# A vision tower in two loops: two groups of 32 images, each group's choice of features inside a loop

**Profile.** The page is one execution under the profiler, slowest core; times in us unless marked ns, Lnnn a source line. Parts: engine busy times, 40 slices in busy tenths (PEclk is TensorE's granted clock), DMA queues, the critical chain, the costliest instruction groups (busy, mean ns, idle before and its releaser), DMA issues.

```text
span 1279.1 us, 35708 instructions
## 1 busy us (share of the span) xinstructions
PE 1080.9 (85%) x12640; PEld 1008.6 (79%) x12640; DVE 958.3 (75%) x3118; ACT 781.5 (61%) x2300; POOL 806.4 (63%) x953
## 2 busy tenths in 40 slices
PE   0689999999999999997731139999999999999998
PEld 0588888888888888886611139999999999899998
DVE  2457887777787778777468977877878778787784
ACT  2367777777777777775337415555555555555554
POOL 3457777777777777773100047777777777777773
PEclk9889999999999999998655559999999999999999
DMA  6786777777777677740000025555555555555553
GB/s 132 174 189 161 176 186 171 172 185 175 172 174 187 169 175 185 175 129 7 1 1 1 0 65 165 167 168 171 166 169 167 169 167 170 172 163 169 168 168 112
DMA packets 167749, 185.25 MB, mean 145 GB/s; under 512 B 30795, under 2 KB 149046, under 8 KB 167574
## 3 DMA queue, kind: packets, MB, share of 16 engines
q1 hardware_dynamic: 142998, 107.47, 34.9%
q0 software_dynamic: 24576, 75.52, 20.3%
HBM read 158.93 MB, written 14.35 MB: 135 GB/s over the span
## 4 chain that ended last, share of the span: by engine, by line
issue 26%; POOL 25%; PE 14%; DVE 13%; ACT 10%; DMA 6%; SPq 3%; DVEq 0%; ACTq 0%; POOLq 0%
POOL arena L560 24%; DMA arena<-ffn_table,index 5%; DVE stats L793 3%; PE ps L1265 2%; PE ps L1228 2%; PE ps L1266 2%; SPq L405 1%; ACT hn L586 1%; PE ps L1231 1%; DVE fresh L865 1%; DVE tab_rows L917 1%; PE ps L1229 1%; PE ps L1230 1%; PE ps L1233 1%; DVE mv L804 1%
## 5 line engine op out<-in xcount | busy, mean ns | idle before, releaser
L560 POOL DMA_INDIRECT arena<-ffn_table,index x384 | 395.8, 1031 | 228.2 <-issue 222.1
L504 POOL TENSOR_TENSOR work<-arena,work 128x1568 f16<-128x1568 f32 x64 | 203.6, 3181 | 98.1 <-ACT work L595 98.1
L749 ACT ACTIVATE work<-ps 128x392 f16<-128x392 f32 x192 | 95.5, 497 | 191.7 <-PE ps L1234 151.1
L1428 PE MATMUL ps<-arena,work 128*98 128x192 f16 x768 | 189.4, 247 | 10.7 <-DVE work L1149 9.1
L1208 PE MATMUL ps<-wtok_h,work 128*98 128x192 f16 x768 | 192.6, 251 | 0.0
L1210 PE MATMUL ps<-wtok_h,work 128*98 128x192 f16 x768 | 192.6, 251 | 0.0
L1209 PE MATMUL ps<-wtok_l,work 128*98 128x192 f16 x768 | 192.6, 251 | 0.0
L1430 PE MATMUL ps<-arena,work 128*98 128x192 f16 x768 | 188.9, 246 | 0.0
L1429 PE MATMUL ps<-arena,work 128*98 128x192 f16 x768 | 188.9, 246 | 0.0
L741 ACT ACTIVATE work<-ps 128x768 f16<-128x768 f16 x192 | 148.7, 809 | 28.1 <-PE ps L1401 25.8
L1127 DVE TENSOR_TENSOR index<-groups_f,ps 32x6 uint32<-32x6 f32 x256 | 38.8, 151 | 101.4 <-DMA arena<-ffn_table,index 98.5
(11 more groups left out here) (229 smaller groups left out, 3607.4 us busy)
## 6 DMA issues: line engine op xcount, KB each, us to landing
arena<-in_x_dram SPq DMA_DIRECT2D x384, 196.0 KB, 3.9
work<-work SPq DMA_DIRECT2D x192, 49.0 KB, 2.0
out_dram<-fresh SPq DMA_DIRECT2D x64, 147.0 KB
arena<-ffn_table,index POOLq DMA_INDIRECT x384
ffn_table<-tab_rows SPq DMA_DIRECT2D x32, 144.0 KB, 4.2
wm_in<-in_L_ffn_w_mfc_dram SPq DMA_DIRECT2D x32, 72.0 KB, 3.4
wf_a<-in_L_ffn_w_proj_dram SPq DMA_DIRECT2D x32, 48.0 KB, 3.2
wf_b<-in_L_ffn_w_proj_dram SPq DMA_DIRECT2D x32, 24.0 KB, 3.1
```

Of the source, the lines that this page charges most:

```text
L504: pool.tensor_tensor(x_l[0:KX, p, :, :, :], by_pairs(p), x_h[0:KX, p, :, :, :], ALU.subtract).then_inc(x_l_ready, 1)
L560: pool.indirect_dma_start(gathered[g][:, s, :], None, table, bass.IndirectOffsetOnAxis(index[g % 2][:, s:s + 1], 0)).then_inc(rows_in[g], 16)
L1428: nc.tensor.matmul(o, hid_h[:, s, half], w_high, start=(s == 0), stop=False)
```

**Starting point.**

- time, median of 3 runs: 1282.36 us (1281.81 to 1283.94)
- the profiled execution's own time: 1280.94 us
- its span: 1279.1 us
- TensorE busy (matmul): 1080.9 us, 85%
- VectorE busy: 958.3 us, 75%
- ScalarE busy: 781.5 us, 61%
- GpSimd busy: 806.4 us, 63%
- DMA traffic: 185.25 MB, mean 145 GB/s
- last attention result added (`fresh`, L865): at 636.90 us
- first gather on GpSimd (L560): at 750.99 us

**Reference program.**

```python
h = layernorm(einsum('bnd,de->bne', patches(x), w_proj) + b_proj) * gamma + beta
h = h + attention(layernorm(h), w_qkv, w_proj, b_proj)      # per image
z = layernorm(h)
pooled = z.mean(axis=1)                                     # 64 x 192
ck = relu(pooled @ w1.T) @ w2.T                             # 64 x 3072 scores
mask = topk_mask(softmax(ck), 768)                          # ties: the lower index
h = h + relu(einsum('btd,fd->btf', z, w_mfc) * mask[:, None, :]) @ w_proj_ffn.T
```

**Modification.** The images form two groups of 32. The choice is cut into steps (`choose(g, k)`), one per image step. That of the first group runs in the first loop from step 40 on, that of the second in the second loop from its first step on. An image of a group lies on four partitions of 768 scores. A round counts 2 trial values (one on VectorE, one on ScalarE), and there are 20 rounds for each group. The attention results go to DRAM (`stream`, issued by ScalarE) and come back for the second loop through a ring of 8. Patches have three buffers instead of two, the results a ring of three, the normalised tokens two buffers. The attention result is computed one step later (lag 7, was 6), and the first loop has one step more to drain. The table is written in 24 chunks of 128 features, one in each of the steps 3 to 26. GpSimd's copy into `resid` is gone.

```diff
-    TRIALS = 4
-    ROUNDS = 7
+    GROUPS = 2
+    GB = B // GROUPS
+    QUARTERS = P // GB
+    FQ = F // QUARTERS
+    TRIALS = 2
+    HIGH_ROUNDS, LOW_ROUNDS = 9, 11
+    ROUNDS = HIGH_ROUNDS + LOW_ROUNDS
+    XBUF = 3
+    HRING = 8
+    FRING = 3
...
+    stream = nc.dram_tensor("stream", (B, HALF, 2 * E), F32, kind="Internal").ap()
-        resid = sb("resid", [P, 2 * B, E])
+        h1 = sb("h1", [P, HRING, 2, E])
...
-        LAG1 = 8
+        LAG1 = 9
+        SELECT_FROM = GB + LAG1 - 1
...
+            for m in range(HRING - 1):                     # SyncE, ahead of the second loop
+                load_back(m)
+            for m in range(B):
+                store(m)
+                if m + HRING - 1 < B:
+                    load_back(m + HRING - 1)
...
-                if on(8):
-                    copy_fresh(n - 8, p)                   # GpSimd
...
+            def keep_fresh(m):                             # ScalarE
+                act.wait_ge(resid_ready, m + 1)
+                act.dma_start(stream[m, :, :], summed(m).rearrange("p h e -> p (h e)")).then_inc(fresh_kept[m % FRING], 16)
+            def count_signs(g, r):
+                act.wait_ge(trial_ready, g * (ROUNDS + 2) + r + (1 if r < HIGH_ROUNDS else 2))
+                nc.scalar.activation(signs, key, ACT.Sign, bias=trials[:, 1:2], scale=-1.0,
+                                     accum_out=counts[:, 1:2]).then_inc(count_act, 1)
...
+            def count_below(g, r):                         # VectorE
+                dve.wait_ge(trial_ready, g * (ROUNDS + 2) + r + (1 if r < HIGH_ROUNDS else 2))
+                nc.vector.tensor_scalar(unread[0], key, trials[:, 0:1], 0.0, ALU.is_lt, ALU.add,
+                                        accum_out=counts[:, 0:1]).then_inc(count_ready, 1)
+            def choose(g, k):
+                if k == 0:
+                    shift_pooled(g)
+                if k == 1:
+                    rectify(g)
+                if k in (2, 3):
+                    keep_scores(g, k - 2)
+                if k == 3:
+                    top_of_quarter(g)
+                if k == 4:
+                    distances(g)
+                    start_search(LOW_ROUNDS - HIGH_ROUNDS)
+                if 5 <= k < 5 + HIGH_ROUNDS:
+                    narrow(g, k - 5)
+                if 4 <= k < 4 + HIGH_ROUNDS:
+                    count_below(g, k - 4)
+                if k == 4 + HIGH_ROUNDS:
+                    end_high(g)
+                if k == 5 + HIGH_ROUNDS:
+                    start_low(g)
+                if 6 + HIGH_ROUNDS <= k < 6 + ROUNDS:
+                    narrow(g, k - 6)
+                if 5 + HIGH_ROUNDS <= k < 5 + ROUNDS:
+                    count_below(g, k - 5)
+                if k == 5 + ROUNDS:
+                    tie_counts(g)
+                if k == 6 + ROUNDS:
+                    chosen(g)
+                if k == 7 + ROUNDS:
+                    number_slots(g)
+                if k in (8 + ROUNDS, 9 + ROUNDS):
+                    keep_slots(g, k - 8 - ROUNDS)
...
-                if on(6):
-                    attention_result(n - 6, p)
-                if on(7):
-                    add_attention(n - 7, 1 - p)
+                if on(7):
+                    attention_result(n - 7, 1 - p)
+                if on(8):
+                    add_attention(n - 8)
...
+                choose(0, n - SELECT_FROM)                 # last in VectorE's step of the first loop
...
                 if on(1):
-                    write_index(n - 1, (q - 1) % UN)
+                    write_index(n - 1)
+                choose(1, n)                               # second in VectorE's step of the second loop
                 if on(4):
                     low_hidden(n - 4)
```

More of the change, by code:

```diff
@@ L109, in vit_tower @@
             if 6 * E <= NG * B else None
-        w2T = [t[0:R, :, :].rearrange("p g b -> p (g b)").bitcast(F32) for t in (lo_T, hi_T)]
+        w2T = sb("w2T", [R, F])
         wtok_h = sb("wtok_h", [P, JM, E], F16)
@@ L121, in vit_tower @@
         wq_bl = sb("wq_bl", [P, 3 * E], F16)
[L123 to L126, removed]
+        split = sb("split", [P, 2 * XBUF * N * JH], F16)
+        x_h, x_l = (split[:, k * XBUF * N * JH:(k + 1) * XBUF * N * JH]
+                    .rearrange("p (u a t k) -> p u a t k", u=XBUF, t=N, k=2) for k in range(2))
+        planes = split[:, :].rearrange("p (k u a f) -> p k u a f", k=2, u=XBUF, a=JH // 2)
         wp_a = sb("wp_a", [P, E])
@@ L133, in vit_tower @@
         pair = sb("pair", [P, P])
-        swap = sb("swap", [P, P])
+        turns = [sb(f"turn{q}", [P, P]) for q in range(1, QUARTERS)]
         lower = sb("lower", [P, P])
@@ L236, in vit_tower @@
         weights_in = sem("weights_in")
-        x_in = [sem(f"x_in{p}") for p in range(2)]
+        x_in = [sem(f"x_in{p}") for p in range(XBUF)]
         embed_done = sem("embed_done")
@@ L244, in vit_tower @@
         ffn_ln_kept = sem("ffn_ln_kept")
-        fresh_copied = sem("fresh_copied")
+        fresh_kept = [sem(f"fresh_kept{f}") for f in range(FRING)]
+        back_in = [sem(f"back_in{r}") for r in range(HRING)]
         shift_done = sem("shift_done")
@@ L286, in vit_tower @@
         slots_ready = sem("slots_ready")
-        cross_done = sem("cross_done")
+        scores_kept = sem("scores_kept")
+        turned_done = sem("turned_done")
+        fewer_done = sem("fewer_done")
+        exp_done = sem("exp_done")
+        tie_total_done = sem("tie_total_done")
+        before_done = sem("before_done")
         trial_ready = sem("trial_ready")
@@ L299, in vit_tower @@
         x_h_ready = sem("x_h_ready")
-        x_moved = [sem(f"x_moved{p}") for p in range(2)]
+        x_moved = [sem(f"x_moved{p}") for p in range(XBUF)]
         x_l_ready = sem("x_l_ready")
@@ L304, in vit_tower @@
         hid_h_ready = sem("hid_h_ready")
-        tab_in = sem("tab_in")
+        tab_in = [sem(f"tab_in{c}") for c in range(2)]
         tabT_done = sem("tabT_done")
@@ L308, in vit_tower @@
         tab_ready = sem("tab_ready")
-        tab_out = sem("tab_out")
+        tab_out = [sem(f"tab_out{c}") for c in range(2)]
         slotT_done = sem("slotT_done")
-        slot_copied = sem("slot_copied")
+        slots_copied = sem("slots_copied")
         lohi_ready = sem("lohi_ready")
@@ L348, in at_least, with by_pairs, summed, cross @@
         def at_least(eng, s, value):
-            if not isinstance(value, int) or value > 0:
+            if value > 0:
                 eng.wait_ge(s, value)
-        def by_pairs(p):
-            return patches[p][0:KX, :, 0:JH].rearrange("p t (a k) -> p a t k", k=2)
+        def by_pairs(n):
+            return patches[n % XBUF][0:KX, :, 0:JH].rearrange("p t (a k) -> p a t k", k=2)
         def image(m):
-            return resid[0:HALF, bass.ds(2 * m, 2), :]
+            return h1[0:HALF, m % HRING, :, :]
+        def summed(m):
+            return fresh[0:HALF, m % FRING, :, :]
+        def cross(first, width=1):
+            return ps[:, CROSS, CROSS_AT + first:CROSS_AT + first + width]
+        def sel_span(rows=slice(0, P)):
+            return ps[rows, CROSS, SEL_AT:SEL_AT + SPAN]
+        def members(g):
+            return slice(g * GB, (g + 1) * GB)
         block = ctx.enter_context(nc.Block())
@@ L455, in _, with step1 @@
[L455 to L459, removed]
+            sp.wait_ge(pads_set, 4)
+            load_x(2)
+            def step1(m):
+                move_planes(m)
+                if m + XBUF < B:
+                    load_x(m + XBUF)
+                if 0 <= m - TAB_FROM - 4 < CHUNKS:
+                    store_tab(m - TAB_FROM - 4)
+                if 0 <= m - TAB_FROM < CHUNKS:
+                    load_tab(m - TAB_FROM)
@@ new lines, in _, with load_back, store @@
+            for m in range(B):
+                step1(m)
+            def load_back(m):
+                r = m % HRING
+                at_least(sp, final_ready, m - HRING + 1)
+                sp.dma_start(h1[0:HALF, r, :, :].rearrange("p h e -> p (h e)"), stream[m, :, :]).then_inc(back_in[r], 16)
+            def store(m):
+                f = m % FRING
+                sp.wait_ge(final_ready, m + 1)
+                sp.dma_start(out_rows[m:m + 1, :, :, :].rearrange("b t h e -> (b t) h e"),
+                             summed(m)).then_inc(stored[f], 16)
@@ L461, in _ @@
+            sp.wait_ge(resid_ready, B)
+            for f in range(FRING):
+                sp.wait_ge(fresh_kept[f], 16 * len(range(f, B, FRING)))
+            for m in range(HRING - 1):
+                load_back(m)
+            for m in range(B):
+                store(m)
+                if m + HRING - 1 < B:
+                    load_back(m + HRING - 1)
+            for f in range(FRING):
+                sp.wait_ge(stored[f], 16 * len(range(f, B, FRING)))
         @block.gpsimd
@@ L467, in _ @@
                       allow_small_or_imprecise_dtypes=True)
-            pool.memset(offsets[:, ROUNDS, :], 0.0)
```

(195 more changed lines are left out.)

664 lines of the change are left out of this document (284 added, 380 removed).

**Predicted.** No single engine was taken to bound the removed stretch, a serial ping-pong of VectorE, ScalarE and TensorE; either loop was close to full. Sum: 1282 - 101 + 17 - 10 + 9 = 1197 us, range 1172 to 1225 us.

**Outcome.** New time over old: 1.1919, so slower.

The changed kernel takes 1528.16 us (median of 4 runs, 1526.43 to 1529.38) against 1282.09 us before: a ratio of 1.1919 (95% interval 1.1897 to 1.1941). It is 246 us slower; 1172 to 1225 us had been forecast. The profiled execution has a span of 1527.6 us.

What follows compares the result with a forecast made beforehand.

Steps and rivals of the forecast that it cites:

- steps with a chunk of the table: First loop: images with a chunk take 9.22 us against 7.97; eight chunks fewer give back 8 x 1.25 = 10 us.
- the longer lags: Both loops: the longer lags should keep the waits short, so nothing more was counted for waits.
- The saving between the loops: GpSimd's 111.54 us without gathers before the second loop shrinks to about 10 us, saving about 101 us.
- The work of a round: VectorE, both loops: a 0.90 us count over 768 elements plus four small operations near 0.22 us, about 1.8 us.
- what it adds to a step: First loop: a step with a round takes 8.6 us, 0.6 over 7.97, adding 17 us.
- 0.3 us was forecast: Second loop: with a round VectorE passes GpSimd's pace by about 0.3 us a step, 9 us over 29 steps.
- The counter-case: Both loops: VectorE's waits stay, 58 steps grow by 1.8 us, costing 104 us, ending at 1288 us; chance of slower 0.05.
- 7 forecast: First loop's net growth: 17 us added by rounds, less 10 us given back by eight chunks fewer.

**Why the prediction was wrong.**

**Main cause: a store queued behind loads.** The forecast for the first loop was that steps with a chunk of the table cost as before (9.2 us against 8.0), so that 24 chunks in place of 32 give back 10 us. That step failed: those steps took 20.0 us, for 22 steps. SyncE issued the store of a chunk of the table behind the moves inside SBUF and the six image loads of its step. These wait for a GpSimd subtraction, that for ScalarE's attention sums, and ScalarE, in order, waited ahead of its sums until an earlier chunk's store had freed one of the two row buffers that it writes (183.8 us of waiting). With the store issued two steps earlier and nothing else the kernel took 1344.5 instead of 1528.2 us; with four row buffers and the store left late, 1345.7 (one run). So removing this wait alone gives back 184 of the 246 us lost. With the second cause below already repaired it gives back 290: 1508.2 us with the store left late (one run), 1218.0 with the store issued earlier. The old kernel had the same order of loads and store, but a chunk only in every second step, and none of ScalarE's waits there is for the store.

**Second cause: VectorE held by GpSimd.** The forecast counted nothing for the new phases of the engines ("the longer lags should keep the waits short"). Before, GpSimd's 3.2 us subtraction (the low part of an image) waited for ScalarE's copy in nearly every image (98.1 us in 63 waits) and so fell beside VectorE's statistics. In the changed kernel, with three patch buffers and the copy made two images ahead, that wait was nearly gone (25.4 us in 5 waits). The subtraction then ran beside VectorE operations with their inputs in SBUF and held them until its end: two lines of VectorE, its short operations on the statistics, went from 43 to 182 us. Which part of the change moved it, the buffers, the copy made ahead or the longer lag, no run separates. With the subtraction told to start after the attention result is added, the two lines were back at 43 us and the kernel took 1218.0 instead of 1344.5 us, both with the earlier store. Placed a little too early, behind the kept statistics, it held the next operation instead, and the kernel took 1316.6 us.

**The saving between the loops was right.** About 101 us were forecast. From the last attention product of the first loop to the first result of the second it is 50.3 us, before 148.1: 98 us less.

**The work of a round was near, what it adds to a step was too low.** A round was sized at 1.8 us of VectorE, and took 1.53 us from its first operation to the one behind it. The forecast let VectorE's waits absorb most of that and added 0.6 us to a step of the first loop. With the two collisions removed a step with a round took 9.4 us against 7.9 without, the whole 1.5 us: VectorE's wait in a step, for ScalarE's copy of the normalised tokens, only fell from 1.34 to 1.16 us. In the second loop 0.3 us was forecast (its own figures, 6.3 and 1.8 against 7.9, give 0.2). There the steps with a round took 8.7 us against 7.9 before, 0.8 more, and the loop 519.2 us against 500.2: 19 us where 9 had been counted.

**The counter-case named a real mechanism, but not the main one.** It had VectorE's waits stay as they are, so that each of 58 steps grows by the whole 1.8 us, for 1288 us. In the first loop, with the two collisions removed, steps do grow by a whole round. But most of the loss was in the steps with a chunk of the table, which the choice doesn't touch: 184 of the 246 us by the earlier store alone.

With the two collisions removed the kernel takes 1218.0 us, 21 us above the forecast 1197 and inside its range. Its terms are not all right even there. Against before, the first loop is 10 us longer (7 forecast), the second 22 (9 forecast), the start 5 (nothing forecast), and the stretch between the loops is 99 shorter (101 forecast). That the first loop comes so near is luck: its first 21 steps with a part of the choice took 200.2 us, 35 more than at the 7.87 us of a step without chunk or round, where 17 had been forecast for all of them, and shorter steps elsewhere made up for it. What the sum left out altogether is the order in which the work is queued and the phases in which it runs.

**What to carry to other kernels.**

When work moves into a pipelined loop, follow each buffer's release around: who must issue the store that frees it, what stands ahead of that in the same queue, and whether that waits in turn for the engine that needs the buffer. And where VectorE and GpSimd work side by side, a wait that looks idle may be what keeps them apart: after removing one, look for VectorE operations that became long and end together with a GpSimd operation, and place the GpSimd operation beside VectorE work that a trace shows unheld (here the statistics and operations with an input in PSUM).

**What the runs showed of the hardware that was not expected.**

A wait added to a loop made the kernel 126 us faster (1344.5 to 1218.0 us), because a held instruction blocks its whole engine. In the profile the time held counts as busy: a 98x4 copy took 2.90 us instead of 0.15. Where the long GpSimd operation begins decides which VectorE instruction pays, `ln`, `ffn_ln`, `yT_b` (3.35 us instead of 0.41) or the trials (3.11 instead of 0.22). A queue's issue time also adds up: the six image loads of a step took 3.9 to 5.2 us of SyncE's queue, longer than the 3.5 us from the end of the store's issue to ScalarE's next write into its buffer.
